# Cross attention with a layer norm: mask loads, mask conversions, one projection and the closing tiles in another order

## What was changed

Batch 0's part of the mask is loaded first and has a semaphore of its own; the other three parts follow `m_quad`, which is now one load of an array laid out four times. GpSimd swaps `spread_hi(1)` and `mask_rows(1)` and takes over the `mask_terms` of batches 2 and 3. TensorE projects batch 2's queries ahead of `turn_max(2)`. ScalarE copies batch 1's queries before the first exponential, the last maximum before the quotient's logarithm, and normalises after both. VectorE puts the last quotients between the residuals of batch 2's two tiles. Tile 4 moves to `EARLY`, GpSimd's last tile comes after the last power, ScalarE issues the last store, and `y` has four buffers.

```diff
@@ -49,7 +49,7 @@
     UNITS = B * NG
     TILES = B * QT
 
-    EARLY = [*range(TILES - 2 * QT), TILES - QT - 1]
+    EARLY = [*range(TILES - QT)]
     LATE = [n for n in range(TILES) if n not in EARLY]
     LAST = TILES - QT
     WARM = 6
@@ -123,7 +123,7 @@
         shift = [sb(f"shift{n}", [P, QT]) for n in range(2)]
         var_eps = [sb(f"var_eps{n}", [P, QT]) for n in range(2)]
         rstd = [sb(f"rstd{n}", [P, QT]) for n in range(2)]
-        y = [sb(f"y{n}", [P, QT, D]) for n in range(2)]
+        y = [sb(f"y{b}", [P, QT, D]) for b in range(B)]
 
         least_row = sb("least_row", [P, 1])
         least_all = sb("least_all", [1, 1])
@@ -166,6 +166,7 @@
         s_affine = sem("s_affine")
         s_ctx = [[sem(f"s_ctx{n}{p}") for p in range(PIECES)] for n in range(GROUPS)]
         s_mask = [sem(f"s_mask{n}") for n in range(GROUPS)]
+        s_mask_first = sem("s_mask_first")
         s_look_in, s_quad_in = sem("s_look_in"), sem("s_quad_in")
 
         s_const, s_zero, s_picks, s_neg_zero = sem("s_const"), sem("s_zero"), sem("s_picks"), sem("s_neg_zero")
@@ -176,7 +177,7 @@
         s_q_proj, s_q_mask, s_q_full = sem("s_q_proj"), sem("s_q_mask"), sem("s_q_full")
         s_q_mask_too = sem("s_q_mask_too")
         s_v_proj, s_v_copied, s_v_zero = sem("s_v_proj"), sem("s_v_copied"), sem("s_v_zero")
-        s_masked = sem("s_masked")
+        s_masked, s_masked_too = sem("s_masked"), sem("s_masked_too")
         s_mask_rows, s_mask_too, s_mask_add = sem("s_mask_rows"), sem("s_mask_too"), sem("s_mask_add")
 
         s_max_mm = sem("s_max_mm")
@@ -242,11 +243,14 @@
                 sp.dma_start(wq_sb[:, t, :], wq[:, t, :]).then_inc(s_wq[t], 16)
             sp.dma_start(m_look[:, :], mask_t[1:GROUPS].rearrange("g c r -> (g c r)")
                          .rearrange("(p f) -> p f", p=P)).then_inc(s_look_in, 16)
-            load_mask(0)
+            m_v = mask_t[0].rearrange("c (b q) -> c b q", b=B)
+            for half in HALF:
+                sp.dma_start(m_in[half, 0, 0, :], m_v[:, 0, :]).then_inc(s_mask_first, 16)
             sp.dma_start(wv_sb[:, :, :], wv).then_inc(s_wv, 16)
             load_xT(1)
-            for r in QUARTER:
-                sp.dma_start(m_quad[r, :, :, :], mask_q).then_inc(s_quad_in, 16)
+            sp.dma_start(m_quad[:, :, :, :], mask_q).then_inc(s_quad_in, 16)
+            for half in HALF:
+                sp.dma_start(m_in[half, 0, 1:B, :], m_v[:, 1:B, :]).then_inc(s_mask[0], 16)
             load_ctx(0, 1)
             load_xT(2)
             sp.dma_start(wo_sb[:, :, :], wo).then_inc(s_wo, 16)
@@ -261,13 +265,13 @@
                     for p in range(PIECES):
                         load_ctx(n, p)
                     load_mask(n)
-                for n in range(TILES):
+                for n in (*EARLY[:-1], LATE[0], EARLY[-1]):
                     b, t = divmod(n, QT)
                     if n in EARLY:
                         sp.wait_ge(s_y_early, EARLY.index(n) + 1)
                     else:
                         sp.wait_ge(s_y, LATE.index(n) + 1)
-                    sp.dma_start(o_v[b, :, t, :], y[b % 2][:, t, :]).then_inc(s_stored[b % 2][t], 16)
+                    sp.dma_start(o_v[b, :, t, :], y[b][:, t, :]).then_inc(s_stored[b % 2][t], 16)
                 for n in range(2):
                     for t in range(QT):
                         sp.wait_ge(s_stored[n][t], 16 * (B // 2))
@@ -345,8 +349,13 @@
                 pool.wait_ge(s_mask_too, b)
 
             spread_hi(0, 1)
+            spread_hi(1, 1)
             mask_rows(1)
-            spread_hi(1, 1)
+
+            def mask_terms(b):
+                pool.wait_ge(s_quad_in, 16)
+                pool.tensor_scalar(masked[:, b, :, :], m_quad[:, b, :, :], -BIG, None, ALU.mult).then_inc(s_masked_too, 1)
+                pool.wait_ge(s_masked_too, b - 1)
 
             def rest(blocks):
                 def power(b, t):
@@ -367,9 +376,9 @@
                     m, i = b % 2, EARLY.index(b * QT + t) + 1
                     pool.wait_ge(s_affine, 32)
                     pool.wait_ge(s_normal, i)
-                    pool.tensor_tensor(y[m][:, t, :], y[m][:, t, :], gamma_sb[:, :], ALU.mult).then_inc(s_scaled, 1)
+                    pool.tensor_tensor(y[b][:, t, :], y[b][:, t, :], gamma_sb[:, :], ALU.mult).then_inc(s_scaled, 1)
                     pool.wait_ge(s_scaled, i)
-                    pool.tensor_tensor(y[m][:, t, :], y[m][:, t, :], beta_sb[:, :], ALU.add).then_inc(s_y_early, 1)
+                    pool.tensor_tensor(y[b][:, t, :], y[b][:, t, :], beta_sb[:, :], ALU.add).then_inc(s_y_early, 1)
                     pool.wait_ge(s_y_early, i)
 
                 if blocks > 1:
@@ -387,21 +396,22 @@
                             last = spread(more_hi[:, n - 1, b, :, :, :], kT_hi[(i - 1) % 2], slice(0, P), b)
                         last.then_inc(s_more, 1)
                         pool.wait_ge(s_more, i - 1)
-                for b in range(2, B):
-                    mask_rows(b)
-                    spread_hi(b, blocks)
+                mask_rows(2)
+                spread_hi(2, blocks)
+                mask_rows(3)
+                mask_terms(2)
+                spread_hi(3, blocks)
+                mask_terms(3)
                 for n in range(LAST):
-                    if n in LATE:
+                    power(*divmod(n, QT))
+                    if n:
                         affine(*divmod(n - 1, QT))
-                    power(*divmod(n, QT))
-                    if n and n not in LATE and n - 1 in EARLY:
-                        affine(*divmod(n - 1, QT))
-                affine(*divmod(EARLY[-1], QT))
 
                 pool.wait_ge(s_var, TILES)
                 pool.tensor_tensor(rstd[1][:, :], var_eps[1][:, :], neg_half[:, :].to_broadcast([P, QT]),
                                    ALU.pow).then_inc(s_rstd, QT)
                 pool.wait_ge(s_rstd, TILES)
+                affine(*divmod(EARLY[-1], QT))
 
             take_way(pool, rest)
 
@@ -421,7 +431,7 @@
 
             def mask_rows(b):
 
-                act.wait_ge(s_mask[0], 32)
+                act.wait_ge(s_mask_first, 32)
                 for half in range(2):
                     r = HALF[1 - half]
                     last = act.activation(q_mask[half][r, b, :, :],
@@ -488,8 +498,8 @@
                 def guess_recip(u):
 
                     act.wait_ge(s_weighed, (u + 1) * blocks)
-                    if u >= 1:
-                        act.wait_ge(s_attn, u)
+                    if u >= 2:
+                        act.wait_ge(s_attn, u - 1)
                     act.activation(guess[u % 2][:, :], weigh_bank(u)[:, 0:S], ACT.Ln).then_inc(s_log, 1)
                     act.wait_ge(s_log, u + 1)
                     act.activation(guess[u % 2][:, :], guess[u % 2][:, :], ACT.Exp, scale=-1.0).then_inc(s_guess, 1)
@@ -497,9 +507,7 @@
                 def normalise(b, t):
                     m, i = b % 2, EARLY.index(b * QT + t) + 1
                     act.wait_ge(s_shift, i)
-                    if b >= 2:
-                        act.wait_ge(s_stored[m][t], 16 * (b // 2))
-                    act.activation(y[m][:, t, :], z_of(b, t), ACT.Identity, bias=shift[m][:, t:t + 1],
+                    act.activation(y[b][:, t, :], z_of(b, t), ACT.Identity, bias=shift[m][:, t:t + 1],
                                    scale=rstd[m][:, t:t + 1]).then_inc(s_normal, 1)
 
                 if blocks > 1:
@@ -517,22 +525,21 @@
                 copy_max(0)
                 if blocks == 1:
                     round_q(1)
+                    copy_q(1)
                 for u in range(UNITS):
                     for kb in range(blocks):
                         exps(u, kb)
                     if u == 0:
-                        if blocks == 1:
-                            copy_q(1)
                         round_k(blocks, 0, 1)
-                    normalise_of(u - 2)
-                    if u == 0 and blocks == 1:
-                        copy_max(1)
+                    if u in (0, UNITS - 2) and blocks == 1:
+                        copy_max(u + 1)
                     if blocks > 1 or u == 0:
                         guess_recip(u)
                     elif u > 1:
                         guess_recip(u - 1)
-                    if u + 1 < UNITS and (u or blocks > 1):
+                    if u + 1 < UNITS and (u not in (0, UNITS - 2) or blocks > 1):
                         copy_max(u + 1)
+                    normalise_of(u - 2)
                     if u == V_AT:
                         copy_v(blocks, 0, 1)
                     if u in Q_AT:
@@ -541,7 +548,11 @@
                 normalise_of(UNITS - 2)
                 if blocks == 1:
                     guess_recip(UNITS - 1)
-                normalise(*divmod(EARLY[-1], QT))
+                for t in range(QT):
+                    normalise(B - 2, t)
+                act.wait_ge(s_y, QT)
+                act.dma_start(out.rearrange("b (p t) d -> b p t d", t=QT)[B - 1, :, QT - 1, :],
```

(30 more changed lines are left out.)

## The computation

```python
qs = (q @ wq).reshape(Bq, Lq, H, HD).transpose(0, 2, 1, 3)     # q = x, 32 x 256 x 256; H = 16, HD = 16
ks_ = (k @ wk).reshape(Bq, Lk, H, HD).transpose(0, 2, 1, 3)    # k = v = ctx, 32 x 256 x 256
vs = (v @ wv).reshape(Bq, Lk, H, HD).transpose(0, 2, 1, 3)
scores = jnp.einsum('bhqd,bhkd->bhqk', qs, ks_) / jnp.sqrt(jnp.float32(HD))
scores = jnp.where(mask[:, None, :, :], -jnp.inf, scores)      # mask: True for keys up to a length of 192 to 256
attn_w = jax.nn.softmax(scores, axis=-1)
attn = jnp.einsum('bhqk,bhkd->bhqd', attn_w, vs)
out = attn.transpose(0, 2, 1, 3).reshape(Bq, Lq, H * HD) @ wo + q
mu = jnp.mean(out, axis=-1, keepdims=True)
var = jnp.mean((out - mu) ** 2, axis=-1, keepdims=True)
return (out - mu) / jnp.sqrt(var + EPS) * gamma + beta
```

## The kernel as it stood

| what | value |
|---|---|
| time, median of 3 runs | 69.8 us (69.07 to 69.86) |
| the profiled execution: time, span of its slowest core | 69.9 us, 68.1 us |
| TensorE, VectorE, ScalarE, GpSimd busy | 55.0, 43.5, 30.9, 32.3 us |
| chain that ended last: TensorE, VectorE, ScalarE, loads and stores | 51%, 15%, 7%, 7% |
| projection of batch 2's queries in that chain | 2.10 us |
| loads between 8 and 17 us of the span | 221 to 279 GB/s |

### One profiled run, no edit

One profiled execution on the slowest core, in us unless ns is written; L12 is line 12 of the kernel. 1 busy time (PEld: TensorE's weight loads), 2 busy tenths in 40 slices (PEclk: granted clock), 3 DMA queues, 4 the chain that ended last, 5 costly groups with the idle time before them and its releaser, 6 DMA issues.

```text
span 68.1 us, 1347 instructions; the slowest of 8 cores (64.2 to 68.1 us)
## 1 busy us (share of the span) xinstructions
PE 55.0 (81%) x445; PEld 38.6 (57%) x445; DVE 43.5 (64%) x102; ACT 30.9 (45%) x68; POOL 32.3 (47%) x52
## 2 busy tenths in 40 slices
PE   2999981999897399999999999999969999660000
PEld 2778841987654387476687566476535558340000
DVE  3991484759199928368079359959639199988600
ACT  5900229274933416775916650660974924030000
POOL 4710499994999954700000030040098899556100
PEclk9999999999888888888888888888888888888655
DMA  0628899999833200000000000000002112202240
GB/s 0 220 42 265 221 247 252 268 262 279 250 95 46 64 0 0 0 0 0 10 0 0 5 0 5 10 0 0 0 0 77 45 46 77 77 14 87 82 139 14
DMA packets 4395, 5.45 MB, mean 80 GB/s; under 512 B 544, under 2 KB 3104, under 8 KB 4384
## 3 DMA queue, kind: packets, MB, share of 16 engines
q1 hardware_dynamic: 4384, 5.31, 28.3%
HBM read 4.26 MB, written 1.05 MB: 78 GB/s over the span
## 4 chain that ended last, share of the span: by engine, by line
PE 51%; DVE 15%; ACT 7%; DMA 7%; issue 7%; SPq 6%; POOL 1%; DVEq 0%; POOLq 0%
PE p_w L915 9%; PE sc L882 8%; DMA m_in<-mask_t 7%; PE p_x L932 7%; PE p_x L789 6%; PE mx L822 6%; PE mx L861 4%; DVE masked L600 4%; PE sc L892 3%; ACT probs L484 3%; PE p_w L789 3%; PE sc L949 2%; DVE neg_max L595 2%; PE p_x L773 2%; PE sc L895 1%
## 5 line engine op out<-in xcount | busy, mean ns | idle before, releaser
L484 ACT ACTIVATE probs<-sc 128x512 f32<-128x512 f32 x16 | 8.7, 595 | 9.2 <-PE sc L895 9.2
L323 POOL TENSOR_TENSOR k_hi<-kT_hi,head_rows 64x512 fp32r<-64x512 f32 x8 | 8.5, 1064 | 5.9 <-ACT kT_hi L440 3.8
L358 POOL TENSOR_TENSOR rstd<-var_eps,neg_half 128x1 f32<-128x1 f32 x6 | 3.4, 571 | 16.0 <-DVE var_eps L658 15.1
L595 DVE TENSOR_REDUCE neg_max<-mx 128x16 f32<-128x1024 f32 x8 | 9.8, 1224 | 1.5 <-PE mx L822 1.4
L342 POOL TENSOR_SCALAR q_mask<-m_in 64x512 fp32r<-64x512 uint8 x6 | 9.0, 1495 | 1.3 <-POOL k_hi L323 1.0
L630 DVE TENSOR_TENSOR miss<-p_w,guess 128x256 f32<-128x256 f32 x7 | 3.0, 422 | 8.4 <-ACT guess L495 8.4
L822 PE MATMUL mx<-k_hi,q_mask 128*128 128x256 f32 x32 | 6.5, 330 | 1.6 <-ACT q_mask L447 1.6
L739 PE MATMUL sc<-idle 128*128 128x256 f32 x16 | 6.0, 546 | 1.2 <-DVE idle L551 1.2
L882 PE MATMUL sc<-q_full,k_two 32*128 32x256 f32 x64 | 6.5, 480 | 0.6 <-issue 0.6
L822 PEld LDWEIGHTS mx<-k_hi,q_mask 128*128 128x128 f32 x32 | 4.9, 211 | 3.4 <-ACT q_mask L447 1.8
L932 PE MATMUL p_x<-wo_sb,attn 128*128 128x256 f32 x20 | 6.4, 449 | 0.0
(11 more groups left out here) (94 smaller groups left out, 101.5 us busy)
## 6 DMA issues: line engine op xcount, KB each, us to landing
x_in<-x SPq DMA_DIRECT2D x4, 256.0 KB, 8.4
out<-y SPq DMA_DIRECT2D x8, 128.0 KB, 2.3
xT<-x_t SPq DMA_DIRECT2D x3, 256.0 KB, 6.0
cT<-ctx_t SPq DMA_DIRECT2D x2, 128.0 KB, 3.6
wk_sb<-wk SPq DMA_DIRECT2D x2, 128.0 KB, 3.2
xT<-x_t SPq DMA_DIRECT2D x2, 128.0 KB, 4.4
wq_sb<-wq SPq DMA_DIRECT2D x2, 128.0 KB, 4.4
wv_sb<-wv SPq DMA_DIRECT2D x1, 256.0 KB, 5.9
```

Of the source, the lines that this page charges most:

```text
L323: return pool.tensor_tensor(to, kT[r, :, b % PB, :].bitcast(F32).unsqueeze(2).to_broadcast([r.stop - r.start, NG, HH, BK]), head_rows[r, : ...
L484: last = act.activation(probs[u % 2][:, half * 2:half * 2 + 2, :], sc[:, half * 2:half * 2 + 2, 0:S], ACT.Exp, scale=SCALE)
L595: dve.tensor_reduce(row_neg[u % 2][:, kb, :, :, :] if blocks > 1 else by_half(neg_max[u % 2]), mx[:, :, :].rearrange("p h (t r c) -> p h t ...
```

## Timing with the edit

The kernel now needs 5.2% less time.

The kernel takes 66.1 us (65.8 to 67.12, 4 runs), measured beside 69.83 us before; the ratio is 0.948, with a 95% interval of 0.936 to 0.960.

The account below looks back on a forecast made before the run. TensorE was taken to set the pace in the middle, with chains through other engines before and behind it. Gains of 0.4 + 1.0 + 0.5 + 0.6 = 2.5 us from 69.8 gave 67.3 us, range 66.2 to 68.5.

Parts of the forecast that it names:

- Start, 0.4 us from a shorter first mask: At the kernel's start, loading batch 0's mask alone, 96 KB fewer, was to shorten the chain's wait by 0.4 us.
- Unit 1, 1.0 us from the shorter wait for VectorE's maximum: In unit 1, moved conversions and the earlier projection were to cover TensorE's 1.57 us wait, for a net 1.0 us.
- the forecast new wait: In unit 1, the copy behind the turning was to delay the next maximum product, about 0.5 us with the hand-over.
- Last scores, 0.5 us from the earlier copy of the maximum: Before the last scores, the earlier copy was to remove most of TensorE's 0.58 us wait: 0.5 us.
- End, a gain of 0.6 us: At the end, removing TensorE's wait less GpSimd's longer closing tile was to bring the last store about 0.6 us earlier.
- the 1.13 forecast: At the end, TensorE's 1.13 us idle for the last quotients was to vanish by moving batch 2's second residual.
- the 2.5 us forecast: Over the whole kernel, the gains at start, unit 1, last scores and end were to sum to 2.5 us.

## Afterwards

### Why the prediction was wrong

The main cause of the measured outcome is the middle of the change: two mask conversions moved from VectorE to GpSimd, the projection of batch 2 ahead of the turning, and batch 1's queries copied before the first exponential. With these alone the kernel took 66.08 us beside 69.71, as much as the whole change gained (69.83 to 66.1). The rest of the change, at the start and the end, nets to almost nothing. How the three share the gain was not measured: the projection moved ahead alone left the time at 69.46 us beside 69.59, and the other two were not run alone.

- **Start, 0.4 us from a shorter first mask: of the forecast size, not clear of noise.** The first maximum product starts at 11.58 us on the mean of the eight cores, before at 12.02. But kernels with the old loads lie between 11.39 (only the last store moved) and 12.02, those with the new ones between 11.47 and 11.58.
- **Unit 0: left out of the sum.** Copying batch 1's queries earlier was in the diff, and no term stood for it. On core 0 TensorE had waited 0.54 us for that copy; from the first scores to the end of the second it took 5.62 us and takes 5.03.
- **Unit 1, 1.0 us from the shorter wait for VectorE's maximum: right in size on core 0.** From the end of the second scores to the fourth maximum product 3.82 us became 2.70, with the forecast new wait (0.56 us) ahead of that product. Elsewhere the old wait was shorter: with only the last store moved it was 0.74 us on one core, and the stage took 2.53 us there.
- **Slowest core: the step that put the time outside the range.** The sum was made from the rows of one core, itself at a granted clock of 0.81, and the chip was taken to be eight of it; cores that fall behind the others stood in it at nothing. Before the change TensorE stood idle for 2.0 us in unit 1, and on some cores its granted clock then fell to 0.50, the lower level, so that the projection behind it took 3.0 to 3.5 us and not 1.9. That was so on 2 of the 6 cores before that were not at a lower clock for most of the span, and on 2 of 8 with only the last store moved; in the six traces with the wait shortened or filled, it was so on none of 48 cores. The whole change gained 2.3 us on core 0 of the profiled executions and 3.7 us in the time. On the mean of several executions cores at a granted clock of 0.95 or more span 64.4 us before and 63.2 after, the slowest core 67.1 and 64.1: the slowest core gained 1.8 us more than a core at full clock.
- **What stays open there.** No time isolates the price of the fall. With the wait filled by 3.7 us of products of zeros, the clock held in unit 1 on all cores; cores at full clock then span 1.8 us more and the slowest core only 0.3 more, at 69.87 us beside 69.59. That speaks for the clock. With the projection moved ahead alone, the clock held in unit 1 and the kernel still took 69.46 us beside 69.59; in its one trace two cores fell at the start and another began late. That the rest of the gain is the clock in unit 1 is thus supported by traces and spans and not proved by a time, and what keeps cores from falling behind elsewhere with the whole middle stays open.
- **Last scores, 0.5 us from the earlier copy of the maximum: nothing gained.** Between the seventh and the eighth scores 4.29 us became 3.22 on core 0. But the weighing behind them waits for the quotients of unit 5, and these end 5.17 us after the start of the seventh scores before and 5.23 us after the change. So TensorE's wait only moved, from 1.00 us ahead of the scores to 1.07 us behind them.
- **End, a gain of 0.6 us: wrong.** The wait for the last quotients shrank by 1.2 us on core 0 (1.72 us, now 0.56), near the 1.13 forecast. But the prediction let the last power follow GpSimd's tile with hardly a delay, and counted VectorE's closing passes as before. In the trace the power waits 1.7 us beyond the variance for tile 4's passes, and VectorE's closing passes take 1.84 us beside GpSimd's, not 0.88. From last product to the end of the last pass 3.98 us became 6.89. With tile 4 put back on VectorE the last pass ended 1.0 us earlier, so tile 4's passes on GpSimd cost 1.0 us; from last product to the end of the last pass 6.03 us remained, and what of that the other moves cost was not measured. The Trainium skill, "SBUF — State Buffer", section "Who interferes with whom", says that a VectorE operation with two inputs in SBUF contends with a GpSimd operation that reads SBUF. The 1.84 us agree.
- **The stores: a gain that was not forecast.** From the last pass to the end of the span 4.22 us became 2.56. ScalarE's queue is not the reason: alone it left about 4 us, and without it the changed kernel has 2.9. In the longer cases a trickle of some 10 GB/s goes on for up to about 1.5 us behind the bulk of the store. On all 40 traced cores with the old end a load of 16 KB of instructions ran beside the last store, and the store's last packet landed 0.6 to 1.1 us after that load; on the 16 cores of the changed kernel, with its last store on either queue, there was none. That makes the load the likely cause and the gain one that nobody planned; no run moved the load.

Thus the 2.5 us forecast come near the 2.3 us of one core by errors that cancel: from the seventh scores to the end of the last pass core 0 lost 1.8 us (16.89 became 18.70) where 1.1 were to be gained, and the stores gave back 1.7.

### What to carry to other kernels

Before summing a path on the slowest core of one profile, compare each stage over all eight cores: a stage that takes 3.8 us on some and 5.4 on others points to a clock that fell behind a wait, and the slowest core then loses more than a path on one core shows. To remove one such wait need not show in the time: with the projection alone moved it did not, as other cores were late elsewhere. When work moves to an engine off the path, look at what that engine must still finish between the last value it needs and the last value it hands on. To fill a wait, size the filler from records of the same shape: here eight products stood as 16 records and took 3.72 us.

### What was not expected of the hardware

- A wait of 1.97 to 2.04 us was followed by a fall of the granted clock on cores 2 and 3 and by none on cores 0, 1, 4 and 5 of one execution. With only the last store moved the same wait was 0.74 to 2.33 us; the clock fell on two of the four cores with 2.0 us or more and on none with less.
- A lower clock at the start of some cores is in the kernel of before and in three of the experiments' traces: from the first maximum product to the first scores 5.6 to 6.1 us, elsewhere 3.9 to 4.8.
- VectorE's closing pair of passes took 0.88, 1.34 or 1.84 us, by how long GpSimd's passes ran beside them. A mask conversion on VectorE took 0.42 us in the first place after the change (at 14.31); the four on core 0 before took 0.45 to 1.26. So the three in unit 1 took 2.80 us together on that core, and 1.53 on a core of the kernel with only the last store moved.
